# Half of the cross-attention exponentials read PSUM directly, with the negated row maximum as ScalarE's bias

### What does this kernel compute?

```python
def _L0_xattn_ref(q, k, v, Wc, bc):
    # 16 heads of 16 features in 4 groups
    scores = jnp.einsum('bghsd,bgtd->bghst', qh, kh) * scale
    probs = jax.nn.softmax(scores, axis=-1)
    out = jnp.einsum('bghst,bgtd->bghsd', probs, vh)
    out = out.transpose(0, 3, 1, 2, 4).reshape(b, s, D_MODEL)
    return out @ Wc.T + bc

x = _layernorm(x + _L0_attn_ref(x, ...), axis=-1)
x = _layernorm(x + _L0_xattn_ref(x, ctx_512, ctx_512, ...), axis=-1)
x = _layernorm(x + _L0_ffn_ref(x, ...), axis=-1)
```

### What does the change do?

The maximum is written negated. VectorE adds it for the first eight heads only (f = 0). For the other eight ScalarE reads the scores from PSUM, one head (64 columns) per instruction, with the head's negated maximum as a per-partition bias, and writes the exponentials to SBUF. Before it writes, it waits until the tile two back has been turned. The semaphore of the subtractions counts one per tile, and three of TensorE's waits for the subtractions become waits for the exponentials: that of the filler products, that of the next scores into the same banks, and one at the end of the stage.

```diff
             def exponentials(q, f):
 
-                act.wait_ge(s_sub, 2 * q + f + 1)
                 heads = prob[q % 2][:, f * XH // 2:(f + 1) * XH // 2, :]
-                ins = nc.scalar.activation(heads, heads, ACT.Exp)
-                if f == 1:
-                    ins.then_inc(s_pe, 1)
+                if f == 0:
+                    act.wait_ge(s_sub, q + 1)
+                    nc.scalar.activation(heads, heads, ACT.Exp)
+                    return
+                if q >= 2:
+                    act.wait_ge(s_pt[1], q - 1)
+                for r in range(NR):
+                    for h in range(2):
+                        n = 4 * r + 2 * f + h
+                        ins = nc.scalar.activation(heads[:, 2 * r + h, :],
+                                                   sc_all[:, r, f * P + h * SEQ:f * P + (h + 1) * SEQ],
+                                                   ACT.Exp, bias=pmax[:, n:n + 1])
+                ins.then_inc(s_pe, 1)
...
                     if q >= 1:
-                        dve.wait_ge(s_sub, 2 * q)
+                        dve.wait_ge(s_sub, q)
...
                     tred(pmax[:, :].rearrange("p (r c) -> p r c", r=NR),
-                         sc_all[:, :, 0:2 * P].rearrange("p r (c t) -> p r c t", t=SEQ), AX_X, ALU.max
-                         ).then_inc(s_mx, 1)
+                         sc_all[:, :, 0:2 * P].rearrange("p r (c t) -> p r c t", t=SEQ), AX_X, ALU.max,
+                         negate=True).then_inc(s_mx, 1)
...
-                    for f in range(2):
+                    for f in range(1):
                         tt(prob[q % 2][:, 8 * f:8 * f + 8, :].rearrange("p (r h) t -> p r h t", r=NR),
...
-                           .to_broadcast([P, NR, 2, SEQ]), ALU.subtract).then_inc(s_sub, 1)
+                           .to_broadcast([P, NR, 2, SEQ]), ALU.add).then_inc(s_sub, 1)
...
                     if p >= 1 and has(p + 2):
 
-                        pe.wait_ge(s_sub, 2 * (p + 2))
+                        pe.wait_ge(s_pe, p + 2)
                         keep_busy(2, ps_sc[0][:, 2 * P:4 * P], ones[:, :], wc[:, 0, :])
...
-                        pe.wait_ge(s_sub, 2 * q)
+                        pe.wait_ge(s_pe, q)
                     for f in range(2):
                         for b in range(2):
                             for r in range(NR):
...
                     if not has(p):
-                        pe.wait_ge(s_sub, 2 * TT)
+                        pe.wait_ge(s_pe, TT)
                         first_products(0, 2)
```

### What did one profiled run look like?

How to read it: one execution, slowest core, us unless ns; L and a number is a source line. 1 busy time by engine, 2 the same in 40 slices (tenths; PEclk the granted TensorE clock), 3 DMA queues, 4 the chain that set the end, 5 groups by cost and what they waited for, 6 DMA issues and landing times.

```text
span 539.5 us, 11559 instructions
## 1 busy us (share of the span) xinstructions
PE 493.7 (92%) x3946; PEld 442.0 (82%) x3947; DVE 326.2 (60%) x673; ACT 230.0 (43%) x444; POOL 121.9 (23%) x182
## 2 busy tenths in 40 slices
PE   8999989999999999999999889889899999999820
PEld 7989879789788797897987767778799999999820
DVE  5366493774855936648648688767554444444446
ACT  4464454553453545544535466542333333333300
POOL 2021131320200202202003444884000000000354
PEclk9999999999999999999999899999999999999965
DMA  6828898796796965957856587872128686891223
GB/s 210 289 74 295 270 372 286 228 345 237 228 357 197 303 221 201 339 169 230 325 159 262 226 329 291 309 256 81 31 55 347 244 312 238 353 369 40 67 82 126
DMA packets 56892, 126.17 MB, mean 234 GB/s; under 512 B 11680, under 2 KB 31520, under 8 KB 56864
## 3 DMA queue, kind: packets, MB, share of 16 engines
q1 hardware_dynamic: 49424, 116.36, 62.1%
q10 hardware_dynamic: 5904, 5.25, 3.0%
q0 software_dynamic: 1536, 4.20, 2.5%
HBM read 72.79 MB, written 53.00 MB: 233 GB/s over the span
## 4 chain that ended last, share of the span: by engine, by line
PE 69%; DVE 11%; DMA 7%; issue 7%; ACT 3%; POOL 2%; DVEq 0%; SPq 0%; ACTq 0%; POOLq 0%
PE ps_qkgv L1310 16%; PE ps_qkgv L1582 14%; PE ps_y L1362 8%; PE ps_y L1613 8%; PE ps_qkgv L1322 7%; DMA wf_raw<-in_wf 6%; PE ps_o L1347 3%; DVE wf_l L949 3%; PE ps_s L1336 2%; PE ps_y L1478 2%; PE ps_s L1631 2%; POOL v_all L803 1%; PE ps_y L1422 1%; DVE pmax L1061 1%; DVE prob L1068 1%
## 5 line engine op out<-in xcount | busy, mean ns | idle before, releaser
L727 POOL TENSOR_TENSOR sq_acc<-sq_acc,o_sq 128x512 f32<-128x512 f32 x30 | 44.7, 1491 | 212.3 <-ACT o_sq L537 209.6
L1310 PE MATMUL ps_qkgv<-xh,w_l 128*128 128x512 f32 x192 | 65.7, 423 | 0.0
L1310 PE MATMUL ps_qkgv<-xh,w_h 128*128 128x512 f32 x192 | 59.6, 391 | 0.6 <-ACT w_h L499 0.6
L1310 PE MATMUL ps_qkgv<-xl,w_h 128*128 128x512 f32 x192 | 59.9, 393 | 0.0
L949 DVE TENSOR_TENSOR wf_l<-wf_raw,wf_h 128x1162 fp32r<-128x1162 f32 x30 | 55.0, 1835 | 0.0
L901 DVE SCALAR_TENSOR_TENSOR go<-tg,ps_o 128x512 f32<-128x512 f32 x32 | 22.0, 688 | 45.4 <-issue 27.1
L550 ACT ACTIVATE wf_h<-wf_raw 128x1162 fp32r<-128x1162 f32 x30 | 35.3, 1176 | 22.3 <-DMA wf_raw<-in_wf 22.3
L1310 PEld LDWEIGHTS ps_qkgv<-xh,w_h 128*128 128x128 f32 x192 | 36.0, 188 | 9.1 <-ACT w_h L499 0.8
L1310 PEld LDWEIGHTS ps_qkgv<-xl,w_h 128*128 128x128 f32 x192 | 36.0, 188 | 8.2
L1582 PE MATMUL ps_qkgv<-w_l,xt_h 128*128 (+1 forms) x160 | 40.2, 333 | 1.7 <-DVE xt_l L1149 1.7
L921 DVE TENSOR_TENSOR acc<-acc,ps_y 128x512 f32<-128x512 f32 x28 | 19.0, 686 | 34.3 <-PE ps_y L1362 34.3
(11 more groups left out here) (242 smaller groups left out, 1141.9 us busy)
## 6 DMA issues: line engine op xcount, KB each, us to landing
wf_raw<-in_wf SPq DMA_DIRECT2D x30, 581.0 KB, 5.8
wf_hi<-wf_h SPq DMA_DIRECT2D x30, 581.0 KB, 6.3
wf_lo<-wf_l SPq DMA_DIRECT2D x30, 581.0 KB, 3.4
w_h<-wf_hi SPq DMA_DIRECT2D x32, 544.0 KB, 5.5
w_l<-wf_lo SPq DMA_DIRECT2D x24, 544.0 KB, 8.7
x_sorted<-zero SPq DMA_DIRECT2D x8, 1024.0 KB, 7.6
w_raw<-in_wa SPq DMA_DIRECT2D x16, 384.0 KB, 6.3
w_l<-wf_lo SPq DMA_DIRECT2D x8, 416.0 KB, 10.3
```

Of the source, the lines that this page charges most:

```text
L727: nc.gpsimd.tensor_tensor(half, half, o_sq[s % 2][:, :], ALU.add).then_inc(s_sqa, 1)
L1310: ins = mm(bank[:, :], w[:, k, which, :], x[:, k, toks], start=(i == 0), stop=(i == len(passes) - 1))
```

### How long did it take before?

| | us |
|---|---|
| median of 3 runs (lowest, highest) | 542.15 (541.58, 545.27) |
| the profiled execution: time, span | 541.34, 539.5 |
| TensorE matmul busy, share of the span | 493.7, 92% |
| VectorE | 326.2, 60% |
| ScalarE | 230.0, 43% |
| GpSimd | 121.9, 23% |

### What did the forecast say?

The chain of waits, through VectorE before, was to run through ScalarE's exponentials, filler and value products. Five filler steps (7 to 8 us) and two first steps (about 1.2 each) gave about 10 us: 552 us, range 546.5 to 557.

### What happened to the run time?

New time over old: 1.0337, so slower.

The changed kernel took 561.33 us (median of 4 runs, 558.8 to 564.0) against 542.15 us (541.58 to 545.27): a ratio of 1.0337, 95% interval 1.0285 to 1.039. It is slower by 3.4%, outside the predicted range.

What follows compares the result with a forecast made beforehand.

Steps and rivals of the forecast that it cites:

- VectorE's saving of 0.64 us per step: Cross steps: one subtraction, about 0.64 us, comes off VectorE in each of eight steps.
- a round of 8.0 us instead of 6.59: Middle cross steps, value products to value products: 4.70 us to the exponentials, plus 0.5, 1.8 and 1.0.
- the prediction's sum: Cross stage: five filler steps cost 7 to 8 us, the first two about 1.2 each; later stages start about 10 later.
- Small term: ScalarE's second-half exponentials: 310 ns per 64-column activation with bias, 0.2 to 0.24 us apart, eight in about 1.75 us.

### Why the prediction missed: right order, wrong clock

**What was right.** The prediction said that VectorE's saving of 0.64 us per step would not show, that the eight small activations would cost about 1.75 us instead of 0.52, and that the filler products, made to wait for them, would put filler and value products in series behind ScalarE, for a round of 8.0 us instead of 6.59. Measured in the changed kernel: the eight activations take 1.74 us, and VectorE's last operation before the value products ends 2.0 us before the filler starts. With extra filler products that keep the clock up, and the changed order as it is, the round was 8.15 us and the kernel took 549.98 us, 8.1 more than the 541.91 of the kernel before beside it: close to the 10 us of the prediction's sum. In that trace the cross stage grew by 9.7 us, about 1 us of it one of the extra products.

**The step that failed.** The prediction priced a round by adding the delays to TensorE durations of the trace before, where TensorE ran at full clock through the whole cross stage, and came to about 10 us in all. It had no term for the clock: the longer pauses that the new order opens in TensorE, and the lower clock behind them, stood at nothing. In the changed kernel TensorE waited 6.9 us in five pauses ahead of the filler, up to 1.72 us in one piece; in the kernel before, it waited 2.9 us in five ahead of the value products. In the stretch from 327 to 334 us it was busy 4.76 of 7 us at a granted clock of 0.99, and from 334 to 341 us the granted clock was 0.52, close to the lower of its two levels (1.2 of 2.4 GHz). That round took 10.49 us instead of the 8.15 at full clock, and the 2.34 us are the longer TensorE pieces of the chain to within 0.01 us. Filling the pauses with products that compute nothing brought the clock back to 1.00 and the time from 561.33 to 549.98 us: about 11 us, the larger part of the 19.2 us lost. Not every fall stands behind the filler: the first, at about 313 us, follows a pause of 3.61 us (2.56 before) in which TensorE waits for a copy of x that ScalarE makes behind the eight activations.

The Trainium skill (TensorE: Matmul & The Clock Gate, section "A second HAM failure mode: psum-queue depth-cycling") tells of another kernel, with bf16 products that cycle through PSUM banks, in which frequent short idle times between groups of matmuls make the clock swing between its two levels. This trace, with f32 products, shows the same swing: stretches at 1.00 and at 0.50 to 0.53 by turns.

**The main cause.** It is the filler's new wait on exponentials that had become long, through both of its effects. With the filler in a bank that nobody reads, so that it waits for no exponential, and all the rest of the change in place, the kernel took 545.64 us: of 19.2 us lost, 15.7 are gone, both the serial round (a later round took 6.31 us) and, in the later rounds, the half clock. What is left lies mostly at the start of the stage, where the eight activations delay the copy of x (4.5 of the 4.9 us by which the cross stage of this run is longer than before). With the wait left as changed but one activation of 512 columns for the second half (without its maximum), it took 544.46 us. So most of the loss needs the wait and the eight small activations together: taking out either one takes back most of it.

**What is not settled.** The moved wait alone, put into the kernel before, took 548.77 us, 6.9 more than the 541.91 beside it, with executions from 544.33 to 550.8. Its trace, of the fastest of them, shows a round of 7.03 us at full clock and accounts for 2 to 3 us; the other three had a lower mean clock (0.957 to 0.960 against 0.973), but no trace of one is there to show where. With one activation for the second half, two of ten executions took 550.88 and 552.48 us at mean clocks of 0.947 and 0.951, also untraced. Nor do these traces show what decides whether the clock falls: in the kernel before TensorE was busy only 3.21 of 7 us from 306 to 313 us, and the clock was 1.00 there and in the next stretch.

**Small term.** One activation with the bias was estimated at 310 ns and took 336, the next one was to start 0.2 to 0.24 us later and started 0.20 us later. The prediction's 1.75 us for eight goes by the lower end of that spacing, which is the one measured: 1.74 us. The Trainium skill (ScalarE: Activation LUTs, section "What ACT_TABLE_LOAD costs") gives figures from which an activation of 64 columns with one pointer operand is estimated at about 332 ns (186, 53 and 93), and this trace agrees with its 336 ns. By the overlap of about 93 ns that the same section states, the starts would be an estimated 0.24 us apart; here they were 0.20, by (1.74 - 0.336) / 7.

### What carries over to other kernels?

When a wait of an engine is moved behind longer work of another, list what that engine has in program order behind the wait, filler included: here 1 us of products that compute nothing, and 1.1 us of useful ones that needed none of these exponentials, came into series. Then look at the pauses this opens in TensorE and price the rest of the stage at the lower clock as well, as a second case of the forecast. Filler that has to hold the clock should write a bank that no slow reader shares, so that it can run while TensorE would wait: with that done, and all else as changed, the kernel took 545.64 us instead of 561.33.

### What did the runs show of the hardware?

In the changed kernel the clock fell at about 334 us, behind a stretch in which TensorE was still busy 4.76 of 7 us and no pause was longer than 1.72 us; it was back at 1.00 one round later and fell again at about 355 us. When TensorE was given more products to do in this kernel, its other work unchanged, the kernel became 11.35 us faster. Activations of 64 columns with a bias from SBUF, each 336 ns long, follow each other every 0.20 us on ScalarE.
